# Flat masks of one head in sixteen groups of a pass instead of both heads in eight

## The diff under test

In passes from the third on, every second group is split where it was every fourth, and in a split group only one head has a flat mask: head 0 and head 1 by turns. The XOR handles one head (1280 elements a partition in a pass of ten blocks) where it handled two (2560). In such a group the own head's mask meets 66 columns and its flat mask 66; the other head's mask meets 132 and the adjacency 66, in a matmul of its own. The flat buffer has four places of half the size. Group 31, one of the two at the end of a pass, is now a split group.

```diff
@@ -100,11 +100,15 @@
 
     SIDES = [slice(0, BANKS // 2), slice(BANKS // 2, BANKS)]
 
-    RZ = 2
+    RZ = 4
 
     def split(k, g):
 
-        return k >= 2 and g % 4 == 1
+        return k >= 2 and g % 2 == 1
+
+    def own_head(k, g):
+
+        return g // 2 % HP if split(k, g) else None
 
     def splits_before(i):
 
@@ -138,9 +142,9 @@
         masks_raw = sb("masks_raw", [P, RING * HP * G * MC // 4], F32)
         masks = masks_raw[:].bitcast(FP8).rearrange("p (r h t m) -> p r h t m", r=RING, h=HP, t=G)
         masks16 = masks_raw[:].bitcast(U16).rearrange("p (r h t m) -> p r h t m", r=RING, h=HP, t=G)
-        flat_raw = sb("flat", [P, RZ * HP * G * MC // 4], F32)
-        flat = flat_raw[:].bitcast(FP8).rearrange("p (r h t m) -> p r h t m", r=RZ, h=HP, t=G)
-        flat16 = flat_raw[:].bitcast(U16).rearrange("p (r h t m) -> p r h t m", r=RZ, h=HP, t=G)
+        flat_raw = sb("flat", [P, RZ * G * MC // 4], F32)
+        flat = flat_raw[:].bitcast(FP8).rearrange("p (r t m) -> p r t m", r=RZ, t=G)
+        flat16 = flat_raw[:].bitcast(U16).rearrange("p (r t m) -> p r t m", r=RZ, t=G)
 
         prods = flat_raw[:, 0:4 * PX].rearrange("p (b k x w) -> p b k x w", b=2, k=2, w=W)
 
@@ -626,8 +630,10 @@
                     return
                 m16 = width(i // NG) // 2
                 dve.wait_ge(masks_ready, i + 1)
-                nc.vector.tensor_tensor(flat16[:, splits_before(i) % RZ, :, :, 0:m16],
-                                        masks16[:, i % RING, :, :, 0:m16], group_adj(i),
+                g = i % NG
+                nc.vector.tensor_tensor(flat16[:, splits_before(i) % RZ, :, 0:m16],
+                                        masks16[:, i % RING, own_head(i // NG, g), :, 0:m16],
+                                        adj16[:, g * G:(g + 1) * G, 0:m16],
                                         ALU.bitwise_xor).then_inc(flat_ready, 1)
 
 
@@ -750,6 +756,7 @@
                 if k:
                     finish_step(k - 1, g)
             and_adj(NG * NPS - 1)
+            xor_adj(NG * NPS - 1)
 
             for s, js in enumerate(SIDES):
                 for n in range(js.start // 2, js.stop // 2):
@@ -825,20 +832,20 @@
                 i = NG * k + g
                 n = g * G + t
                 js = slice(j * P, (j + 1) * P)
-                own = split(k, g)
+                own = own_head(k, g)
                 for h in range(HP):
                     bank, o = head_place(j, h)
-                    w = VQ if own else VA
+                    w = VQ if h == own else VA
 
                     nc.tensor.matmul(psum[:, bank, o:o + w], masks[:, i % RING, h, t, js], vals[:, n, h, 0:w],
                                      start=n == 0 and o == 0, stop=False, skip_group_check=True)
-                if not own and j < BANKS:
+                if own is None and j < BANKS:
                     o = psum[:, j, 0:HP * VA].rearrange("p (h w) -> p h w", h=HP)[:, :, VQ:VA]
                     return nc.tensor.matmul(o, adj8[:, n, js], vals[:, n, :, VA:VT], start=False,
                                             stop=n == NT - 1, skip_group_check=True)
                 for h in range(HP):
                     bank, o = head_place(j, h)
-                    edges = flat[:, splits_before(i) % RZ, h, t, js] if own else adj8[:, n, js]
+                    edges = flat[:, splits_before(i) % RZ, t, js] if h == own else adj8[:, n, js]
                     last = nc.tensor.matmul(psum[:, bank, o + VQ:o + VA], edges, vals[:, n, h, VA:VT],
                                             start=False, stop=n == NT - 1, skip_group_check=True)
                 return last
```

## What the kernel has to compute

```python
h_prime = (x @ weight.T).reshape(n, heads, f_out)          # n 8192, heads 4, f_out 32
alpha_src = jnp.sum(h_prime * att_src, axis=-1)
alpha_dst = jnp.sum(h_prime * att_dst, axis=-1)
C = alpha_src[None, :, :] + alpha_dst[:, None, :]
adj_t = adj_matrix.T[..., None]
tau = adj_t * jnp.exp(jnp.maximum(0.2 * C, C))
att_weights = tau / jnp.sum(tau, axis=1, keepdims=True)
z = jnp.einsum('mnh,nhf->mhf', adj_t * att_weights, h_prime)
out = layernorm(x + z.reshape(n, heads * f_out) + bias)
```

## The kernel as it stood

| | us |
|---|---|
| median of 3 runs | 1498.47 (1493.2 to 1501.38) |
| profiled execution, time | 1494.02 |
| profiled execution, span | 1492.2 |
| TensorE (PE) busy | 1407.9 |
| ScalarE (ACT) busy | 1386.6 |
| VectorE (DVE) busy | 1352.6 |
| L629 DVE, the XOR, x96 | 138.0 |
| L621 DVE, the AND, x448 | 613.7 |

### Profiler output for the unedited kernel

The page is one execution under the profiler, slowest core; times in us unless marked ns, Lnnn a source line. Parts: engine busy times, 40 slices in busy tenths (PEclk is TensorE's granted clock), DMA queues, the critical chain, the costliest instruction groups (busy, mean ns, idle before and its releaser), DMA issues.

```text
span 1492.2 us, 59313 instructions
## 1 busy us (share of the span) xinstructions
PE 1407.9 (94%) x27660; PEld 1398.2 (94%) x27660; DVE 1352.6 (91%) x1673; ACT 1386.6 (93%) x1272; POOL 138.5 (9%) x137
## 2 busy tenths in 40 slices
PE   8777699999999999999999999999999999999997
PEld 7676699999999999999999999999999999999897
DVE  0579898899998999999999989999989999989997
ACT  1289999999999999999999999999999999999994
POOL 3000010010000200000201000200002000012000
PEclk8589999999999999999999999999999999999999
DMA  6983299944878827889728888548789266685200
GB/s 163 117 172 137 92 141 133 139 93 121 78 69 126 130 69 129 72 103 113 112 83 116 71 105 128 96 110 94 69 124 134 68 116 57 83 116 110 78 2 16
DMA packets 91216, 152.45 MB, mean 102 GB/s; under 512 B 3789, under 2 KB 78298, under 8 KB 90970
## 3 DMA queue, kind: packets, MB, share of 16 engines
q0 software_dynamic: 59136, 67.12, 50.9%
q1 hardware_dynamic: 31834, 81.54, 15.8%
HBM read 332.66 MB, written 17.31 MB: 235 GB/s over the span
## 4 chain that ended last, share of the span: by engine, by line
ACT 44%; PE 43%; DVE 1%; issue 1%; POOLq 0%; DVEq 0%; POOL 0%
ACT masks_raw L441 43%; PE psum L833 27%; PE psum L837 10%; PE psum L842 6%; ACT stage L449 0%; DVE stage L643 0%; DVE bn L674 0%; ACT vals L427 0%; POOLq L121 0%; DVE stage L646 0%; DVE flat L579 0%; DVE stage L657 0%; DVE stage L653 0%; DVE stage L664 0%; DVE x_res L670 0%
## 5 line engine op out<-in xcount | busy, mean ns | idle before, releaser
L833 PE MATMUL psum<-vals,masks_raw 128*128 128x132 f16 (+1 forms) x16384 | 1351.8, 214 | 62.9 <-DVE masks_raw L621 36.6
L441 ACT ACTIVATE masks_raw<-drow,s_steep 128x1280 fp8e4<-128x1280 f32 (+2 forms) x1148 | 1338.8, 1270 | 7.6 <-PE psum L842 6.9
L833 PEld LDWEIGHTS psum<-vals,masks_raw 128*128 128x128 fp8e4 x16384 | 1196.2, 97 | 67.6 <-issue 37.3
L837 PE MATMUL psum<-vals,adj 128*128 128x132 f16 x5376 | 963.6, 222 | 1.7 <-issue 1.7
L621 DVE TENSOR_TENSOR masks_raw<-masks_raw,adj 128x2560 uint16<-128x2560 uint16 (+2 forms) x448 | 613.7, 1370 | 35.1 <-issue 34.6
L510 DVE TENSOR_SCALAR masks_raw<-drow,s_neg 128x1280 fp8e4<-128x1280 f32 (+2 forms) x644 | 516.4, 827 | 17.0 <-PE psum L842 11.2
L837 PEld LDWEIGHTS psum<-vals,adj 128*128 128x128 fp8e4 x5376 | 519.4, 97 | 1.9 <-issue 1.9
L842 PE MATMUL psum<-vals,flat 128*128 128x66 f16 x3712 | 235.8, 192 | 0.4 <-issue 0.4
L842 PEld LDWEIGHTS psum<-vals,flat 128*128 128x128 fp8e4 x3712 | 226.4, 96 | 0.3 <-issue 0.3
L380 POOL DMA_DIRECT2D adj<-in_adj_dram x112 | 90.9, 822 | 1214.1 <-PE psum L842 915.8
L842 PE MATMUL psum<-vals,adj 128*128 128x66 f16 x1920 | 180.4, 192 | 1.1 <-issue 1.1
(11 more groups left out here) (59 smaller groups left out, 215.3 us busy)
## 6 DMA issues: line engine op xcount, KB each, us to landing
adj<-in_adj_dram POOLq DMA_DIRECT2D x80, 640.0 KB, 10.6
vals<-vals_dram SPq DMA_DIRECT2D x48, 792.0 KB, 4.9
drow<-dst_scores_dram SPq DMA_DIRECT2D x10, 1280.0 KB, 9.7
vals_dram<-vals SPq DMA_DIRECT2D x15, 792.0 KB, 3.3
adj<-in_adj_dram POOLq DMA_DIRECT2D x16, 512.0 KB, 8.3
adj<-in_adj_dram POOLq DMA_DIRECT2D x16, 384.0 KB, 30.2
vals<-in_xT_dram SPq DMA_DIRECT2D x8, 512.0 KB, 5.8
x_res<-in_x_dram SPq DMA_DIRECT2D x5, 640.0 KB, 4.7
```

Source lines behind the costliest of these rows:

```text
L441: last = nc.scalar.activation(masks[:, i % RING, h, t, 0:width(k)], d[:, h], ACT.Sigmoid, scale=STEEP, bias=s_steep[:, n, hh:hh + 1], satu ...
L833: nc.tensor.matmul(psum[:, bank, o:o + w], masks[:, i % RING, h, t, js], vals[:, n, h, 0:w], start=n == 0 and o == 0, stop=False, skip_gro ...
L837: return nc.tensor.matmul(o, adj8[:, n, js], vals[:, n, :, VA:VT], start=False, stop=n == NT - 1, skip_group_check=True)
```

## Timing with the edit

Change in run time: +0.32%.

The changed kernel took 1501.41 us (median of 12 runs, 1497.67 to 1506.09) where the kernel before, timed beside it, took 1496.51 us (12 runs, 1493.2 to 1501.38). The ratio is 1.0032, with a 95% interval of 1.0016 to 1.0047: slower by about 4.9 us, small but outside the noise. The profiled executions lie further apart, 1492.2 and 1500.7 us of span.

What follows compares the result with a forecast made beforehand. The prediction took passes to be limited alternately by ScalarE's compares and by TensorE, with the change acting directly only in TensorE's. It added 2 us for the lost merged matmuls to 1498.5, about 1500 us, range 1489 to 1512.

Steps and rivals of the forecast that it cites:

- The change acts only in the passes that TensorE limits: Passes alternate between ScalarE and TensorE limits; ScalarE's work is unchanged, so direct effect comes only where TensorE limits.
- Same columns, and the lost merging adds 0.4 us a pass, 2 us in all: TensorE groups: two split take 5.99 us against 5.94; eight pairs add 0.4 us a pass, 2 us over six passes.
- VectorE has slack for two half XORs: VectorE, off the chain: two halves cost at most 0.14 us more than one whole, 96 times, 13 us over 1250.
- The late XOR of group 31, the last of a pass, is covered by TensorE's wait for the eviction at the boundary of passes: End of a pass: the XOR is long done where masks run ahead; elsewhere TensorE waits for the eviction anyway.
- the rival of 12 to 15 us: ScalarE-limited passes: late group 31 XOR and extra VectorE work delay each end about 2 us, 1512 us; slower chance 0.22.
- Sum: 1498.5 + 2: Whole kernel: 1498.5 us before plus 2 us from the TensorE-limited passes, about 1500 us; within 0.5% chance 0.64.

## Review

### Why the prediction was right, and where the rest of the loss came from

The forecast was 1500 us, most likely within 0.5% of the kernel before; 1501.41 us were measured, with a ratio of 1.0032 (1.0016 to 1.0047). The ratio stayed within 0.5%, and the direction is the one that the sum gave; of a loss of 4.9 us the sum had only 2. That the time itself came within 1.4 us is in part luck: the sum began at 1498.5 us, the median of three executions, where twelve gave 1496.5.

The main cause of the measured loss is the supply of TensorE's program. In the profiled executions the six passes that TensorE limits took 613.3 us where 607.0 were, and 5.7 us of these 6.35 are time in which TensorE stood still in the middle of groups (8.3 us where 2.6 were) until the next block of its instructions had landed. The change has 1536 more matmuls, because the adjacency matmul of both heads in one, 132 columns, falls apart into single ones of 66 wherever one head has a flat mask of its own, and eight more groups of a pass are of that kind. The program is used up faster, and its blocks arrive late when adjacency loads run beside them. With the adjacency loads of chunks 2 to 6 left out (all that run after 320 us), the changed kernel took 1496.2 us (5.2 less than with them) and the old one 1498.1: the loss was gone. When the old kernel was given three times the additional matmuls (that adjacency matmul as two in all 24 ordinary groups of a pass), it took 1535.8 us with the loads and 1504.0 us with the same loads left out.

- "The change acts only in the passes that TensorE limits": right. The pass of that kind that was read kept its length, 106.90 us before and after, and of the others only the third pass grew, by 0.6 us.
- "Same columns, and the lost merging adds 0.4 us a pass, 2 us in all": right in kind and near in size. The spacing grew by 1.5 to 1.8 us over six passes. A pair of split groups takes 5.96 us, where the sum had 5.99 and a full and an ordinary one took 5.94.
- "VectorE has slack for two half XORs": right. The halves took 818 ns each where the whole took 1480, so 156 ns more a pair and not 136. With the XORs made as two halves and nothing else changed the kernel took 1496.3 us beside 1496.9, ratio 1.000 (0.9987 to 1.0012).
- "The late XOR of group 31, the last of a pass, is covered by TensorE's wait for the eviction at the boundary of passes": right, and the rival of 12 to 15 us didn't come. TensorE waited up to 0.4 us for that XOR at the end of some ScalarE-limited passes, and then at most 2.7 us for the eviction where it had waited up to 3.4.
- "Sum: 1498.5 + 2": this step left a term out. It priced the additional matmuls by their spacing alone, as if the instructions were always there. The page showed none of this in the sum of busy time; the signs of it were the small "issue" waits of TensorE inside groups, 4.1 us from 355 to 1310 us already in the kernel before. With only the matmul count of the change, and VectorE's work as it was, the kernel lost 4.0 us (ratio 1.0023, 1.0008 to 1.0037), most of the whole. The sum lacked this term: by the medians about 3 of the 4.9 us lie beyond the spacing.
- Also unpriced: the clock. Each of the 16 boundary waits of 3.4 to 3.5 us in the eight traces came with a stretch at 1.2 GHz, which cost 1.3 to 2.8 us. The changed kernel waits shorter there, and half clock cost it 3.3 us where 4.3 were. Without the adjacency loads it was 4.7 us where the old kernel lost 7.3, which may be why nothing was left of the loss there; that this holds beyond the two traces isn't shown.

What stays open: each kernel has one trace. How the 4.9 us of the medians split into late program, spacing and clock is known for the profiled executions only, and these lie 8.5 us apart. In the trace of the kernel with the matmul count alone the late program was 1.3 us and the clock 1.9 us of 4.6 in the six passes. That the adjacency loads are needed for the loss is shown by times of several executions; why an instruction packet starts late beside them isn't. Smaller or more evenly spread loads weren't tried.

### What to carry to other kernels

A matmul costs its columns and also two instructions of program, itself and its weight load. Where, as here, TensorE runs short matmuls back to back for a millisecond and large transfers run beside it, count its instructions, and look for "issue" waits in the middle of a group of matmuls: in this kernel they were the sign of a supply near its limit, and 5.5% more matmuls cost more than their spacing said. A merged matmul is then worth more than the few nanoseconds it saves, and a change that keeps the columns equal but splits instructions isn't neutral.

### What the runs showed of the hardware

- The loss by late program grows much faster than the program: over the six passes 2.6 us with 217 instruction packets, 3.9 and 8.3 us in the two kernels with 229, 30.8 us with 253. The instruction queue holds 0.9% to 1.1% of the DMA time in all of them, so neither its share nor its bytes show the trouble.
- A packet itself took about 1 us in quiet and loaded stretches alike (median 0.96 us); what varied was when it began, within four matmuls of a block's start in a quiet stretch and 4.2 us late in the loaded one shown. The Trainium skill, page "DMA: Bandwidth & Descriptors", section "Queues, rings and completion order", says that a DMA engine takes its queues in turn, packet by packet. That fits a late start with an unchanged duration; that this is the mechanism here, no run shows.
- Matmuls of 66 columns followed each other every 30.4 ns and those of 132 every 58.3 ns at the full clock (means of the kernel before, from the third pass on, between matmuls of one width). The Trainium skill, page "TensorE: Matmul & The Clock Gate", section "Wait — 56ns, not 53.3ns?", gives the columns at 2.4 GHz and about 2.5 ns, an estimate of 30.0 and 57.5 ns; the trace agrees within 1 ns.
- In the eight traces TensorE ran at 1.2 GHz for a while after every one of the 16 boundary waits of 3.4 to 3.5 us. Of the 20 such waits of 2.6 to 3.2 us this was so for 11, and it kept 2.4 GHz after 9.
